# Two residual tiles handed on one by one, the weights' lower clamp on GpSimd, and counts, sums and keys in later places

**Trace summary.** How to read it: one execution, slowest core, us unless ns; L and a number is a source line. 1 busy time by engine, 2 the same in 40 slices (tenths; PEclk the granted TensorE clock), 3 DMA queues, 4 the chain that set the end, 5 groups by cost and what they waited for, 6 DMA issues and landing times.

```text
span 178.6 us, 3089 instructions; the slowest of 8 cores (173.7 to 178.6 us)
## 1 busy us (share of the span) xinstructions
PE 154.3 (86%) x1216; PEld 112.8 (63%) x1221; DVE 130.2 (73%) x278; ACT 90.3 (51%) x160; POOL 55.1 (31%) x52
## 2 busy tenths in 40 slices
PE   6498888988698889979499999979999899998892
PEld 2165655655487647835288988868898688844341
DVE  2719898878857993998687599959299108479972
ACT  3417867766564664377245364556624232634130
POOL 8103009999903499300005600000000000031850
PEclk9999999999979999999969999999999999999999
DMA  5869999910799200000000000000000000000001
GB/s 109 157 76 292 333 301 284 280 58 6 213 294 359 77 4 0 0 0 0 0 4 0 0 2 0 4 0 0 4 0 0 0 0 4 0 2 0 0 11 52
DMA packets 9360, 13.05 MB, mean 73 GB/s; under 512 B 1090, under 2 KB 8066, under 8 KB 9090
## 3 DMA queue, kind: packets, MB, share of 16 engines
q1 hardware_dynamic: 8930, 12.46, 24.6%
q10 hardware_dynamic: 416, 0.39, 0.8%
HBM read 12.59 MB, written 0.26 MB: 72 GB/s over the span
## 4 chain that ended last, share of the span: by engine, by line
PE 49%; DVE 30%; ACT 9%; DMA 4%; issue 4%; SPq 1%; POOL 1%; POOLq 1%; ACTq 0%; DVEq 0%
PE psum L1389 6%; PE psum L1336 5%; PE psum L1297 4%; PE psum L1374 4%; PE psum L1359 4%; DMA ident<-in_ident 4%; DVE nmax L521 2%; PE psum L1284 2%; DVE ternary L687 2%; PE psum L1263 2%; ACT heads L917 1%; DVE nmax L628 1%; PE psum L1243 1%; PE psum L1251 1%; DVE wsum L543 1%
## 5 line engine op out<-in xcount | busy, mean ns | idle before, releaser
L1396 PE MATMUL psum<-warm,onesb 128*128 128x512 bf16 x79 | 21.7, 415 | 2.1 <-POOL eps L369 1.6
L431 POOL TENSOR_TENSOR ternary<-ternary 128x704 f32<-128x704 f32 x1 | 1.7, 1677 | 54.9 <-DVE ternary L729 54.9
L1336 PE MATMUL psum<-xnT,Wq 128*128 128x256 f32 x64 | 16.9, 415 | 0.5 <-ACT xnT L909 0.5
L397 POOL TENSOR_SCALAR turned<-small,idxf 128x768 bf16<-128x768 f32 x6 | 13.1, 2207 | 11.2 <-DVE heads L509 11.2
L1389 PE MATMUL psum<-heads,work 128*128 128x256 f32 x64 | 15.2, 383 | 0.7 <-ACT work L1015 0.7
L905 ACT ACT_TABLE_LOAD x11 | 14.1, 1283 | 1.9 <-issue 1.8
L1396 PEld LDWEIGHTS psum<-warm,onesb 128*128 128x128 bf16 x83 | 8.0, 104 | 11.1 <-issue 2.8
L1336 PEld LDWEIGHTS psum<-xnT,Wq 128*128 128x128 f32 x64 | 12.8, 210 | 2.5 <-issue 0.7
L1389 PEld LDWEIGHTS psum<-heads,work 128*128 128x128 f32 x64 | 11.6, 190 | 2.3 <-ACT work L1015 1.0
L1001 ACT ACTIVATE work<-psum 128x512 bf16<-128x512 f32 x8 | 4.8, 597 | 12.0 <-PE psum L1336 12.0
L521 DVE TENSOR_REDUCE nmax<-psum 128x8 bf16<-128x1024 f32 x8 | 9.8, 1221 | 1.0 <-PE psum L1210 0.9
(11 more groups left out here) (251 smaller groups left out, 378.5 us busy)
## 6 DMA issues: line engine op xcount, KB each, us to landing
Wq<-in_Wq SPq DMA_DIRECT2D x1, 2048.0 KB, 11.6
heads<-in_Wo SPq DMA_DIRECT2D x1, 2048.0 KB, 16.9
ternary<-in_Wg0T SPq DMA_DIRECT2D x1, 1024.0 KB, 13.5
ternary<-in_Wu0T SPq DMA_DIRECT2D x1, 1024.0 KB, 16.0
ternary<-in_Wd0T SPq DMA_DIRECT2D x1, 1024.0 KB, 19.1
Wg<-in_Wg SPq DMA_DIRECT2D x1, 640.0 KB, 10.9
Wu<-in_Wu SPq DMA_DIRECT2D x1, 640.0 KB, 11.5
Wd<-in_Wd1T SPq DMA_DIRECT2D x1, 640.0 KB, 9.7
```

What stands on the lines that cost most here:

```text
L397: p.tensor_scalar(OH[:, r, :], iota[:, :], idxf[:, DC + r:DC + r + 1], None, ALU.is_equal).then_inc(oh_ready, 1)
L1336: last = mm(bank(n % 2)[:, D * i:D * (i + 1)], Wq1[:, c, HD1 * h:HD1 * (h + 1)], xnT[:, c, :, :].rearrange("p t n -> p (t n)"), start=(c = ...
L1396: mm(bank(b), onesb[:, :], warm[:, :], start=True, stop=True)
```

**Old kernel.**

| what | value |
|---|---|
| median of 3 runs | 180.36 us (180.2 to 182.59) |
| the profiled execution | 180.43 us, span 178.6 us (core 0; the others 173.7 to 176.2) |
| busy: PE, DVE, ACT, POOL | 154.3, 130.2, 90.3, 55.1 us |
| chain that ended last | PE 49%, DVE 30%, ACT 9% |
| 48 to 53 us: PE busy, granted clock | 4.70 of 5.00 us, 0.66 |
| 88 to 95 us: PE busy, granted clock | 6.46 of 7.00 us, 0.76 |
| other stretches from 38 to 88 us: granted clock | 1.00 |
| one half sum, L543 (DVE) | 1.21 us |
| one rounding of a weight, L406 (POOL) | 1.98 us |
| two key products each (8 instructions), L1323 | 1.95 us |
| one-hot build of `OH`, L397 (POOL), 6 instructions | 13.1 us, 26.81 to 39.93 |

**Computes.**

```python
x = x + attn0(layernorm(x), ctx, pos)        # 32 heads of 8, rotary; ends with attn @ Wout + bout
x = x + ffn0(layernorm(x))                   # below
x = x + attn1(layernorm(x), ctx)             # 16 heads of 128, 8 key heads: k = ctx @ Wk, v = ctx @ Wv
x = x + ffn1(layernorm(x))                   # fp8 with two column orders (up_idx, down_idx)

def bitlinear(x, w):                         # ffn0 = bitlinear(silu(bitlinear(x, wg)) * bitlinear(x, wu), wd)
    y = hadamard(x)
    s = 127 / max|y| per row                 # q = clip(round(y * s), -128, 127) / s
    scale = max(mean(|w|), 1e-5)             # one number for the whole matrix
    wq = clip(round(w / scale), -1, 1) * scale
    return q @ wq.T
```

**Change tried.** The output products are made tile by tile, tile 0's transposes ahead of the end of the last unit, and VectorE norms tile 0 before it adds tile 1. GpSimd rounds the first weight, and does the lower clamp of all three; VectorE keeps the upper clamp. ScalarE rounds the second weight in two halves. The third weight's sums, its scale and its clamp move behind the quantization and into the feed-forward; the last two key products move from before the gate and up products to the end of the feed-forward, in place of filler products, and filler products are put between the projections. `OH` is built by a form with a second operation (times 1.0).

```diff
@@ -50,7 +50,7 @@
 
 STRIP = 32
 J = P // STRIP
-SUM_STEPS = (2, 4, 6, 7, 8)
+SUM_STEPS = (2, 4, 6, 7)
 TOTAL_STEP = 8
 TERNARY = (slice(0, 2), slice(2, 3))
 SCALE0 = float(HD0) ** -0.5
@@ -70,6 +70,7 @@
 PER_BANK = BANK // VD
 PV_BANKS = -(-H1 // PER_BANK)
 V1_BANKS = (2, 3, 2, 3)
+K1_BANKS = (4, 6, 7, 6)
 
 ORDER1 = [2 * (j + J * (s // 2)) + s % 2 for j in range(J) for s in range(SLOTS)]
 
@@ -394,7 +395,7 @@
                 pool.wait_ge(ut_ready, DC)
                 pool.wait_ge(packed_ready, 2 * TILES)
                 for r in range(R1):
-                    p.tensor_scalar(OH[:, r, :], iota[:, :], idxf[:, DC + r:DC + r + 1], None, ALU.is_equal).then_inc(oh_ready, 1)
+                    p.tensor_scalar(OH[:, r, :], iota[:, :], idxf[:, DC + r:DC + r + 1], 1.0, ALU.is_equal, ALU.mult).then_inc(oh_ready, 1)
 
                 pool.wait_ge(sel_ready, 2)
                 for n in range(2):
@@ -402,11 +403,23 @@
                     p.tensor_tensor(W8[n][:, :, :], W8[n][:, :, :], sel[:, :].unsqueeze(1).to_broadcast([P, R1, D]), ALU.mult).then_inc(w8_sel, 1)
 
                 def ternary_round(n):
-                    pool.wait_ge(winv_ready, 1 if n < 2 else 2)
-                    p.tensor_scalar(raw[:, n, :], raw[:, n, :], winv[:, n:n + 1], RND, ALU.mult, ALU.add).then_inc(rounded2, 1)
-
-                ternary_round(1)
+                    pool.wait_ge(winv_ready, 1 + n // 2)
+                    p.tensor_scalar(raw[:, n, :], raw[:, n, :], winv[:, n:n + 1], RND, ALU.mult, ALU.add).then_inc(rounded, 1)
+
+                def ternary_held(n):
+                    if n:
+                        pool.wait_ge(ternary_ready, n)
+                    if n == 1:
+                        pool.wait_ge(rounded2, 2)
+                    else:
+                        pool.wait_ge(rounded, 1 + n // 2)
+                    p.tensor_scalar(wb[:, :], raw[:, n, :], RND - 1.0, RND, ALU.max, ALU.subtract).then_inc(held, 1)
+
+                ternary_round(0)
+                ternary_held(0)
+                ternary_held(1)
                 ternary_round(2)
+                ternary_held(2)
                 for n in range(4):
                     pool.wait_ge(k1_ready, n + 1)
                     p.tensor_copy(KT1b[:, 2 * n:2 * n + 2, :, :].rearrange("p k t c -> p (k t c)"),
@@ -532,7 +545,7 @@
                 def add_attention0(t):
                     dve.wait_ge(out0_made, t + 1)
                     dve.wait_ge(bias_added, t + 1)
-                    ins_ = v.tensor_tensor(X1[:, t, :], X1[:, t, :], bank(2 + t)[:, 0:D], ALU.add)
+                    ins_ = v.tensor_tensor(X1[:, t, :], X1[:, t, :], bank(2 - t)[:, 0:D], ALU.add)
                     ins_.then_inc(x1_ready, 1)
                     dve.wait_ge(x1_ready, t + 1)
 
@@ -553,13 +566,6 @@
                 def ternary(n):
 
                     outw = (Wg0, Wu0, Wd0)[n][:, :, :].rearrange("p c n -> p (c n)")
-                    if n:
-                        dve.wait_ge(rounded2, n)
-                    else:
-                        dve.wait_ge(rounded, 1)
-                    if n:
-                        dve.wait_ge(ternary_ready, n)
-                    v.tensor_scalar(wb[:, :], raw[:, n, :], RND - 1.0, RND, ALU.max, ALU.subtract).then_inc(held, 1)
                     dve.wait_ge(held, n + 1)
                     v.tensor_scalar(outw, wb[:, :], 1.0, None, ALU.min).then_inc(ternary_ready, 1)
 
@@ -811,28 +817,28 @@
 
                         n = SUM_STEPS.index(u)
                         ternary_sum(n // 2, n % 2)
-                    if u == TOTAL_STEP:
+                    if u == TOTAL_STEP + 1:
                         ternary_scales(0)
-                ternary_sum(2, 1)
                 for t in tiles:
                     add_attention0(t)
                     ln_stats(1, t, X1)
-                for t in tiles:
                     ln_norm(1, t, X1)
                 ternary(0)
-                ternary_scales(1)
                 quantize0(0)
                 ternary(1)
                 quantize0(1)
+                ternary_sum(2, 0)
                 hidden0(0, 0)
                 hidden0(0, 1)
-                ternary(2)
+                ternary_sum(2, 1)
                 hidden0(1, 0)
                 hidden0(1, 1)
+                ternary_scales(1)
                 mix_halves0(0)
                 mix_quarters0(0)
                 scale_hidden0(0)
                 mix_halves0(1)
+                ternary(2)
                 quantize_hidden0(0)
                 mix_quarters0(1)
                 scale_hidden0(1)
@@ -953,9 +959,12 @@
                     act.wait_ge(attT_made, t + 1)
                     s.activation(flat(att0T[:, t, :, :]), bank(t)[:, 0:D], ACT.Copy).then_inc(attT_ready, 1)
 
-                def ternary_round(n):
+
+                def ternary_round(n, half):
                     act.wait_ge(winv_ready, 1)
-                    s.activation(raw[:, n, :], raw[:, n, :], ACT.Copy, scale=winv[:, n:n + 1], bias=RND).then_inc(rounded, 1)
+                    words = I0 * D // P // 2
+                    cols = slice(words * half, words * (half + 1))
+                    s.activation(raw[:, n, cols], raw[:, n, cols], ACT.Copy, scale=winv[:, n:n + 1], bias=RND).then_inc(rounded2, 1)
 
 
                 def queries0(t):
@@ -987,7 +996,7 @@
 
                 def keys1(n):
                     act.wait_ge(k1_made, n + 1)
-                    ps = bank(4 + 2 * (n % 2))
+                    ps = bank(K1_BANKS[n])
                     s.activation(KT1[:, 2 * n:2 * n + 2, :, :].rearrange("p k t c -> p (k t c)"), ps, ACT.Copy).then_inc(k1_ready, 1)
 
                 def values1(n):
@@ -1101,26 +1110,24 @@
                         exps0(u)
                     if u >= 2:
                         outputs0(u - 1)
-                    if u == UNITS:
-                        table(2, ACT.Sqrt)
-                for t in tiles:
-                    attention_turned0(t)
-                ternary_round(0)
-                for t in tiles:
-                    deviation(1, t)
+                attention_turned0(0)
+                table(2, ACT.Sqrt)
+                attention_turned0(1)
+                deviation(1, 0)
+                ternary_round(1, 0)
+                keys1(0)
+                normed_turned(1, 0, bank(3)[:, 0:D])
+                deviation(1, 1)
+                ternary_round(1, 1)
+                normed_turned(1, 1, bank(7)[:, 0:D])
+                keys1(1)
                 down_counts()
-                for t in tiles:
-                    normed_turned(1, t, bank(4 * t + 3)[:, 0:D])
-                for n in range(2):
-                    keys1(n)
-                used_counts()
                 queries0(0)
                 table(3, ACT.Silu)
-                for n in range(2, 4):
-                    keys1(n)
                 silu0(0, 0)
                 silu0(0, 1)
                 queries0(1)
+                used_counts()
                 silu0(1, 0)
                 silu0(1, 1)
                 for t in tiles:
@@ -1136,7 +1143,9 @@
                 for n in range(2, 4):
                     values1(n)
                 deviation(2, 0)
+                keys1(2)
                 quantized_turned0(1)
+                keys1(3)
                 deviation(2, 1)
                 for t in tiles:
                     normed_turned(2, t, bank(5 - t)[:, 0:D])
@@ -1260,7 +1269,7 @@
                 def project0(t):
                     pe.wait_ge(attT_ready, t + 1)
                     for c in range(DC):
-                        last = mm(bank(2 + t)[:, 0:D], att0T[:, t, c, :], Wout0[:, c, :], start=(c == 0), stop=(c == DC - 1))
+                        last = mm(bank(2 - t)[:, 0:D], att0T[:, t, c, :], Wout0[:, c, :], start=(c == 0), stop=(c == DC - 1))
                     last.then_inc(out0_made, 1)
 
 
@@ -1316,11 +1325,9 @@
 
 
                 def keys1(n):
-                    if n >= 2:
-                        pe.wait_ge(k1_ready, n - 1)
                     for i in range(2):
                         kv = 2 * n + i
-                        last = mm(bank(4 + 2 * (n % 2))[:, D * i:D * (i + 1)], Wk1[:, HD1 * kv:HD1 * (kv + 1)], ctxT[:, :, :].rearrange("p t s -> p (t s)"), start=True, stop=True)
+                        last = mm(bank(K1_BANKS[n])[:, D * i:D * (i + 1)], Wk1[:, HD1 * kv:HD1 * (kv + 1)], ctxT[:, :, :].rearrange("p t s -> p (t s)"), start=True, stop=True)
                     last.then_inc(k1_made, 1)
 
                 def values1(n):
@@ -1566,40 +1573,41 @@
                         total_ternary(0)
                     if u == UNITS:
                         values0(u - 1)
+                    if u == UNITS + 1:
+
+                        pe.wait_ge(oh_ready, R1)
+                        turn_attention0(0)
+                        keep_warm(4, 2)
                     if u >= 2:
                         turn_outputs0(u - 2)
                     if 2 <= u < UNITS:
                         values0(u - 1)
```

(49 more changed lines are left out.)

**Estimate beforehand.** From 48 to 61.90 us it took short PE, ACT and DVE steps and DVE's ternary-weight passes as the bound. About 5 us saved, much given back, left 2 us at the end: 180.4 - 2.2 = 178.2 us, range 175.8 to 180.4.

**Effect.** New time over old: 1.1127, so slower.

The changed kernel took 200.57 us (median of 4 runs, 200.22 to 201.05) beside 181.48 us for the kernel before on the same chip, a ratio of 1.1127 (95% interval 1.1081 to 1.1173). Times are medians of all executions, and some of these are a few per cent longer with one die's cores at a lower granted clock; ratios, and every difference worked out from them (times 180.4 us), leave those out. Every core got longer: 194.7 to 198.2 us where it had been 173.7 to 178.6.

A forecast was written before the change was run, and what follows sets the result against it.

The forecast's parts named there:

- GpSimd needs three passes of about 2 us: Ahead of the gate and up products: GpSimd now makes three passes of about 2 us before the second weight is ready.
- A VectorE pass over SBUF seems to stand while GpSimd works; about 1 us: At tile 0's norm and the quantization: VectorE's SBUF passes wait while GpSimd works, a loss of about 1 us.
- The gate and up products start about 4 us earlier: Start of the feed-forward: less VectorE work and faster projections let these products start near 58 us instead of 61.90.
- The third weight inside the feed-forward costs 1.5 us: Its half sums (2 x 1.21 us), scale and upper clamp move into the feed-forward, about half on the path: 1.5 us.
- The fuller PE may lift the low clock at the queries: At the query products near the end: a fuller TensorE may raise its low clock; no separate size given.
- The late mask holds VectorE back, and its slack takes it: GpSimd's mask starts near 84.5 us, not 63.38, holding VectorE's part back; VectorE had waited 2.13 us before 101.80.

**Why the prediction was wrong.**

The forecast was 178.2 us, 1.2% faster, with a range of 175.8 to 180.4 and a chance of 0.04 for slower by over 2%. The changed kernel took 200.57 us, 11% more. The main cause is the lower clamp on GpSimd: with the three clamps alone given back to VectorE the kernel took 187.39 us, a ratio of 1.031 to the kernel before in place of 1.113, so by the ratios 14.7 of about 20 us. The sum itself had a slip without weight: it named 2 us and took off 2.2.

- **GpSimd needs three passes of about 2 us.** This step failed, and it carries the result. The size came from GpSimd's rounding of the same tile (multiply and add, 1975 ns). The clamp (maximum and subtract) took 7161 ns on the same 128x2048 elements; VectorE had done it in 1.22 us. With multiply and add put in its place (and so without the lower clamp) the pass took 1978 ns, and the kernel 186.49 us. The warning stood in the profile page before the change: GpSimd's comparison for the one-hot matrices took 2207 ns for only 768 elements, 2.9 ns an element, beside 0.96 for multiply and add. The Trainium skill (GPSIMD Engine Reference, Engine selection) advises VectorE for an elementwise maximum, and calls GpSimd roughly line-rate with one input. The trace agrees with that rate for multiply and add, and not for maximum and subtract, at 3.5 ns an element.
- **A VectorE pass over SBUF seems to stand while GpSimd works; about 1 us.** The mechanism was right, the size was not: it grows with GpSimd's pass. Beside the slow clamps, factors of two elements a row took 5.92 us instead of 0.23, an addition of 512 elements 4.97 instead of 0.68. It is enough by itself: with VectorE making its own clamps, and GpSimd's three passes going to a buffer that nobody reads, the kernel took 204.51 us, 18.1 us more by the ratios than without those passes. A reduction (1.22 us), a pass from PSUM (0.48 us) and passes over one element a row (0.15 us) kept their length beside GpSimd's. The Trainium skill (SBUF — State Buffer, Who interferes with whom) says that a VectorE operation in a two-port mode and one of GpSimd's lock each other out of a shared port pair for the whole instruction, that a VectorE operation with two SBUF inputs contends with GpSimd's reads, and that a reduction does not contend. The traces agree; the addition, with its two SBUF inputs, was free 2.05 us before GpSimd's pass ended.
- **The gate and up products start about 4 us earlier.** They started 9.0 us later on core 4 (68.15 us, 59.16 before), 7.4 us when counted from the start of GpSimd's one-hot build, which lay 1.6 us later in that execution. Handing on the tiles one by one does what was counted once the clamp is back on VectorE: with clamps and one-hot build as before, core 4 starts the products at 54.31 us, 4.9 us earlier than before the change, or 4.0 counted from the build. The projections took 1.03 and 1.13 us in the changed kernel, and 3.36 us together before, at the lower clock (core 0).
- **The third weight inside the feed-forward costs 1.5 us.** Undoing it gave back 3.6 us: with clamps and build as before the kernel took 1.0307 of the time before, and 1.0110 with the third weight early again. Beside its sums, the total waits behind TensorE's rotation (VectorE stands for 3.98 us until it comes, 3.00 us for the rotation alone before, core 4), and both clamps (1.22 and 0.69 us) lie directly ahead of the first tile's quantization. Up to 1.7 us of the 3.6 may be the clock's: the second group of gate and up products took 1.89 us with the third weight early, 3.57 with it late (core 4).
- **The fuller PE may lift the low clock at the queries.** It did not: the first 16 query products took 5.1 to 5.4 us on seven of eight cores before, and 5.1 to 5.3 us on seven of eight with the change. The dip at the projections went, and a new one came. Between quantization and gate and up products TensorE has nothing now that the keys are late; with clamps and build as before, core 4 has a granted clock of 0.50 (1.2 GHz) from 55 to 60 us, and the two groups of products take 3.60 and 3.57 us instead of 1.90 and 1.89. With the last two key products back in the gap its clock is 1.00, the products take 1.89 us each, and the ratio falls from 1.0307 to 1.0190, 2.1 us.
- **The late mask holds VectorE back, and its slack takes it.** About right: with clamps and build as before VectorE waits 0.38 us for the mask (which takes 2.88 us there, not 4.25), and on core 4 the way from tile 1's residual to the product behind `wdrow` is 16.2 us, 15.7 before the change.
- The slower form of the one-hot build (17.0 us in all, 13.1 before) was not weighed. With the clamps on VectorE it had no effect that can be seen: 1.0312 with it, 1.0307 without. With the clamps on GpSimd it lies in one unbroken run of GpSimd's work ahead of the first clamp, and may have cost up to 3.3 us of the 14.7 (an estimate from the 3.3 us between the scale, ready at 45.77 us, and the rounding's start at 49.05; not run).

**What to carry to other kernels.**

Take the duration of an operation on GpSimd from a row with the same operations, not with the same shape: here one pair cost 1 ns an element and another 3.5. Before a long GpSimd pass is put beside VectorE, list VectorE's SBUF passes in that time; each may wait for its end, whether or not anybody needs what GpSimd makes; reductions, passes from PSUM and passes over one element a row did not wait here. And when filler or independent products leave a gap, look at the clock of the products behind it.

**What the runs showed of the hardware.**

- GpSimd, `tensor_scalar`, 128x2048 float32: multiply and add 1978 ns (to bfloat16) and 1996 ns (to float32), maximum and subtract to bfloat16 7161 ns. For multiply and add the output type makes no difference. Equality alone on 128x768 took 2207 ns, equality and multiply 2860 ns.
- A GpSimd pass can itself be lengthened: started 0.02 us behind VectorE's clamp of 1.21 us it took 8.13 us instead of 7.08.
- A VectorE pass over two elements a row stood for 5.92 us, as long as GpSimd's pass lasted from there; passes over one element a row took their 0.15 us inside the same GpSimd pass. An addition with both inputs in SBUF stood for 4.97 us and was done 2.05 us before GpSimd's pass.
- With clamps and one-hot build as before, TensorE's granted clock fell to 0.50 (1.2 GHz) ahead of the gate and up products after it had been busy for 2.23 of 5.00 us (50 to 55 us, core 4); with 3.81 of 5.00 us in the kernel with the last keys back in their early place it stayed at 1.00.
